# Moving the residual sum of a finished block from VectorE to GpSimd in a deformable convolution

**Profiler page.** One profiled execution on the slowest core, in us unless ns is written; L12 is line 12 of the kernel. 1 busy time (PEld: TensorE's weight loads), 2 busy tenths in 40 slices (PEclk: granted clock), 3 DMA queues, 4 the chain that ended last, 5 costly groups with the idle time before them and its releaser, 6 DMA issues.

```text
span 3199.4 us, 53593 instructions
## 1 busy us (share of the span) xinstructions
PE 3039.7 (95%) x15660; PEld 2474.3 (77%) x15660; DVE 2772.4 (87%) x4851; ACT 2500.9 (78%) x4737; POOL 1680.4 (53%) x1701
## 2 busy tenths in 40 slices
PE   6997898869999999999999999999999999999998
PEld 6997455438888888888888888888888888888888
DVE  6545899969899899999998998999999989989987
ACT  3565677768888888888888888888888888888886
POOL 0001444436656656656666566566566665666652
PEclk9998899989999999999999999999999999999999
DMA  9999999989999999999999999999999999999994
GB/s 319 303 340 304 345 391 386 379 314 404 372 352 357 369 352 363 362 349 370 354 354 372 351 359 369 351 362 361 348 373 354 355 372 350 359 366 352 367 347 175
DMA packets 455894, 1125.96 MB, mean 352 GB/s; under 512 B 42716, under 2 KB 201564, under 8 KB 455696
## 3 DMA queue, kind: packets, MB, share of 16 engines
q0 software_dynamic: 244672, 891.09, 74.7%
q1 hardware_dynamic: 122960, 145.46, 13.3%
q10 hardware_dynamic: 88192, 88.61, 8.0%
HBM read 987.98 MB, written 137.04 MB: 352 GB/s over the span
## 4 chain that ended last, share of the span: by engine, by line
PE 72%; DVE 18%; issue 5%; ACT 3%; DMA 1%; ACTq 1%; DVEq 0%; SPq 0%; POOLq 0%
PE psum_t L1205 51%; PE psum_t L1192 10%; PE psum_t L363 6%; PE psum_t L675 4%; DVE arena L1126 4%; DVE z_sb L1148 3%; DVE val_first L1134 2%; DVE val_lo L1141 2%; ACT val_hi L1090 1%; DVE arena L813 1%; PE psum_t L660 1%; ACTq L270 1%; DVE arena L837 1%; DVE val_lo L485 1%; DVE arena L846 1%
## 5 line engine op out<-in xcount | busy, mean ns | idle before, releaser
L1063 POOL DMA_INDIRECT arena<-table,plan_in x1521 | 1513.5, 995 | 979.9 <-DVE arena L1134 420.4
L1205 PE MATMUL psum_t<-val_hi,w_hi 128*128 128x512 f32 (+2 forms) x3096 | 1239.4, 400 | 0.4 <-ACT z_sb L1099 0.4
L1205 PE MATMUL psum_t<-val_hi,w_lo 128*128 128x512 f32 (+2 forms) x3096 | 1199.2, 387 | 0.0
L1205 PE MATMUL psum_t<-val_lo,w_hi 128*128 128x512 f32 (+2 forms) x3096 | 1196.0, 386 | 0.0
L1076 ACT ACTIVATE psum_t<-arena,plan_in 128x512 f32<-128x512 f32 x1521 | 1044.3, 687 | 160.3 <-DVE arena L1126 146.7
L1126 DVE SCALAR_TENSOR_TENSOR arena<-arena,plan_in,psum_t 128x512 f32<-128x512 f32 x1521 | 1127.4, 741 | 21.5 <-ACT psum_t L1076 21.1
L1205 PEld LDWEIGHTS psum_t<-val_hi,w_hi 128*128 128x128 f32 x3096 | 582.4, 188 | 129.9 <-ACT z_sb L1099 29.1
L1205 PEld LDWEIGHTS psum_t<-val_hi,w_lo 128*128 128x128 f32 x3096 | 581.5, 188 | 120.7
L1205 PEld LDWEIGHTS psum_t<-val_lo,w_hi 128*128 128x128 f32 x3096 | 583.5, 188 | 102.4
L1141 DVE TENSOR_TENSOR val_lo<-psum_t,val_hi 128x1024 fp32r<-128x1024 f32 (+2 forms) x387 | 466.1, 1204 | 226.8 <-ACT val_hi L1090 226.8
L1090 ACT ACTIVATE val_hi<-psum_t 128x1024 fp32r<-128x1024 f32 (+2 forms) x387 | 389.9, 1008 | 279.9 <-PE psum_t L1192 276.1
(11 more groups left out here) (91 smaller groups left out, 2465.4 us busy)
## 6 DMA issues: line engine op xcount, KB each, us to landing
table<-arena ACTq DMA_DIRECT2D x52, 896.0 KB, 9.3
arena<-x SPq DMA_DIRECT2D x90, 512.0 KB, 8.4
table<-arena ACTq DMA_DIRECT2D x52, 768.0 KB, 7.6
out<-arena SPq DMA_DIRECT2D x136, 256.0 KB, 4.7
arena<-x SPq DMA_DIRECT2D x70, 384.0 KB, 6.6
arena<-table,plan_in POOLq DMA_INDIRECT x1521, 6.6
arena<-w POOLq DMA_DIRECT2D x2, 2304.0 KB, 12.6
plan_in<-plan SPq DMA_DIRECT2D x41, 90.0 KB, 5.3
```

What stands on the lines that cost most here:

```text
L1063: nc.gpsimd.indirect_dma_start(landing(r, i)[:, :], None, rows, bass.IndirectOffsetOnAxis(ap=row.bitcast(u32), axis=0))\
L1205: last = nc.tensor.matmul(psum_acc[:, oc, 0:n], a[:, w, oc * P:(oc + 1) * P], b[:, r % 2, kt, 0:n], start=(w == 0 and a is w2_hi and b is ...
```

**Old kernel.**

- median of 3 runs: 3197.85 us (3196.03 to 3198.32)
- profiled execution: 3201.23 us, span 3199.4 us
- PE (TensorE matmul) busy: 3039.7 us (95%)
- DVE (VectorE) busy: 2772.4 us (87%)
- ACT (ScalarE) busy: 2500.9 us (78%)
- POOL (GpSimd) busy: 1680.4 us (53%)
- third stage, an ordinary tap (transposes at 1561.88 and 1568.25 us): 6.37 us
- a gather of the third stage, from issue to landing (median): 6.6 us
- mean granted TensorE clock: 0.982 of full speed
- chain that ended last, by engine: PE 72%, DVE 18%, issue 5%, ACT 3%

**Reference program.**

```python
def _dcnv2(x, w_off, b_off, w, b, k, pad):
    N, C, H, W = x.shape
    P = k * k
    om = lax.conv_general_dilated(x, w_off, (1, 1), [(pad, pad), (pad, pad)])
    om = om + b_off[None, :, None, None]
    oy, ox = (om[:, :P], om[:, P:2 * P])
    mask = jax.nn.sigmoid(om[:, 2 * P:])
    ...
    sy = oy + base_y[None]
    sx = ox + base_x[None]
    val = _bilinear(x, sy, sx) * mask[:, None]
    out = jnp.einsum('ncphw,ocp->nohw', val, w.reshape(w.shape[0], C, P))
    return out + b[None, :, None, None]
...
h = _bn_lrelu(_dcnv2(x, w_off1, b_off1, w1, b1, 1, 0), g1, bb1, m1, v1)
h = _bn_lrelu(_dcnv2(h, w_off2, b_off2, w2, b2, 3, 1), g2, bb2, m2, v2)
return x + h
```

**Change tried.** The residual sum of the four output groups is taken from DVE and issued by GpSimd. It stands there behind the gathers of tap 8, one sum behind each of the four gathers. Since gathers run up to 18 units ahead, that place in GpSimd's order is passed when the other engines are around tap 4 of the same block. The waits (input loaded, leaky step done) and the signal `finished` stay the same, now on GpSimd. The leaky steps keep their places on DVE. GpSimd's steps run on past the last tap, for the last block's residual.

```diff
             EVACUATE = {3: {0: 0, 1: 1, 2: 2, 3: 3}}
             RELU = {3: {2: 0, 3: 1}, 4: {0: 2, 1: 3}}
-            RESIDUAL = {3: {3: 0}, 4: {0: 1, 1: 2, 2: 3}}
+            RESIDUAL = {8: {0: 0, 1: 1, 2: 2, 3: 3}}
...
             def on_gpsimd(pool):
-                def step(it, r):
-                    if r % TAPS == 0:
+                def residual(it, r, oc):
+                    n = tiles_of(r) * P
+                    b = plan_of(r)
+                    if oc == 0:
+                        pool.wait_ge(x_loaded[b], (it + r // ROUND_TAPS + 1) * 32)
+                    pool.wait_ge(activated, super_of(it, r) * KT1 + oc + 1)
+                    nc.gpsimd.tensor_tensor(stage[:, b, oc, 0:n], z_sb[:, oc, 0:n], stage[:, b, oc, 0:n],
+                                            ALU.add).then_inc(finished, 1)
+
+                def gather(it, r, i):
+                    if r % TAPS == 0 and i == 0:
                         pool.wait_ge(plan_loaded[plan_of(r)], (it + r // ROUND_TAPS + 1) * 16)
-                    for i in range(tiles_of(r)):
-                        u = unit(r, i)
-                        if not isinstance(it, int) or u >= GATHERS:
-
-                            pool.wait_ge(sampled, units_to(it, r, i) - GATHERS)
-                        elif u < SLOTS:
-
-                            if u == 0:
-                                for b in range(2):
-                                    for half in range(2):
-                                        pool.wait_ge(table2_written[b][half], FIRST_CHUNKS // 2 * 32)
-                            pool.wait_ge(sampled1, TILES - SLOTS + u + 1)
-                        elif u == SLOTS:
-
+                    u = unit(r, i)
+                    if not isinstance(it, int) or u >= GATHERS:
+
+                        pool.wait_ge(sampled, units_to(it, r, i) - GATHERS)
...
+                    row = plan_in[:, plan_of(r), i, 4 * TAPS + r % TAPS:4 * TAPS + r % TAPS + 1]
+                    nc.gpsimd.indirect_dma_start(
+                        landing(r, i)[:, :], None, rows,
+                        bass.IndirectOffsetOnAxis(ap=row.bitcast(u32), axis=0))\
+                        .then_inc(gathered[slot(r, i)], 16)
+
+                def step(it, r):
+                    for i in range(GROUP_TILES):
+                        if exists(it, r) and i < tiles_of(r):
+                            gather(it, r, i)
+                        ended = r - r % TAPS - 1
+                        if i in RESIDUAL.get(r % TAPS, ()) and exists(it, ended):
+                            residual(it, ended, RESIDUAL[r % TAPS][i])
+
+                position(pool, step, after=9)
...
-                def residual(it, r, oc):
-                    n = tiles_of(r) * P
-                    b = plan_of(r)
-                    if oc == 0:
-                        dve.wait_ge(x_loaded[b], (it + r // ROUND_TAPS + 1) * 32)
-                    dve.wait_ge(activated, super_of(it, r) * KT1 + oc + 1)
-                    nc.vector.tensor_tensor(stage[:, b, oc, 0:n], z_sb[:, oc, 0:n], stage[:, b, oc, 0:n],
-                                            ALU.add).then_inc(finished, 1)
...
-                        for table, op in ((RELU, relu), (RESIDUAL, residual)):
-                            if i in table.get(r % TAPS, ()) and exists(it, ended):
-                                op(it, ended, table[r % TAPS][i])
+                        if i in RELU.get(r % TAPS, ()) and exists(it, ended):
+                            relu(it, ended, RELU[r % TAPS][i])
```

More of the change, by code:

```diff
@@ L1054, in step @@
+                def gather(it, r, i):
+                    if r % TAPS == 0 and i == 0:
+                        pool.wait_ge(plan_loaded[plan_of(r)], (it + r // ROUND_TAPS + 1) * 16)
+                    u = unit(r, i)
+                    if not isinstance(it, int) or u >= GATHERS:
+                        pool.wait_ge(sampled, units_to(it, r, i) - GATHERS)
+                    elif u < SLOTS:
+                        if u == 0:
                             for b in range(2):
                                 for half in range(2):
-                                    pool.wait_ge(table2_written[b][half], len(range(b, CHUNKS, 2)) * 32)
@@ L1057, in step @@
[L1057 to L1066, removed]
@@ L1068, in on_gpsimd @@
-                position(pool, step)
+                                    pool.wait_ge(table2_written[b][half], FIRST_CHUNKS // 2 * 32)
+                        pool.wait_ge(sampled1, TILES - SLOTS + u + 1)
+                    elif u == SLOTS:
+                        for b in range(2):
+                            for half in range(2):
+                                pool.wait_ge(table2_written[b][half], len(range(b, CHUNKS, 2)) * 32)
+                        pool.wait_ge(chain2, PLACES)
+                    rows = table2
@@ new lines, in gather @@
+                    if isinstance(it, int) and u < SLOTS:
+                        rows = table2[0:FIRST_ROWS, :]
+                    pool.sem_inc(gather_cleared, 1)
+                    row = plan_in[:, plan_of(r), i, 4 * TAPS + r % TAPS:4 * TAPS + r % TAPS + 1]
[3 more added lines that the diff above has]
+                        .then_inc(gathered[slot(r, i)], 16)
```

**After the run.** New time over old: 1.0162, so slower.

The changed kernel takes 3249.73 us (median of 8 runs, 3248.42 to 3253.11) against 3198.02 us for the kernel before on the same chip: ratio 1.0162, 95% interval 1.0151 to 1.0173. It is about 52 us slower.

A forecast was written before the change was run, and what follows sets the result against it. TensorE was taken to set the third stage's pace, waiting for DVE at block ends. Sum: 3198 - 34 (waits) - 5 (transposes) + 5 (contention) + 1 (last block) = 3165 us, range 3154 to 3187.

The forecast's parts named there:

- TensorE sets the pace, and DVE makes it wait about 0.82 us at each block's end: Third stage: a tap takes TensorE 6.37 us; at block ends its transposes wait about 0.82 us for DVE's last sum.
- Taking the residual sums off DVE is worth 34 us, and 5 us more from the transposes: Block's end: three sums leaving DVE's path save 1.8 us, ending the wait, 34 us; faster transposes may give another 5 us.
- GpSimd's sum costs about twice DVE's, 1.37 us each, and its gathers are far enough ahead: On GpSimd: sums estimated at twice DVE's 0.686 us, 5.5 us a block; gathers 18 units ahead absorb the delay.
- Memory contention takes back 5 us: In DVE's busiest stretch, GpSimd's sums may stretch DVE's passes through memory contention; 5 us taken back for the run.
- The strongest way to the other side: stretching above the saving, 3223 us: Both engines reading SBUF stretch DVE 2.4 us a block; TensorE waits 0.6 us longer in 42 blocks, 3223 us; slower 0.08.
- 1 us for the last block: At the kernel's end, the last block's residuals, now on GpSimd, were to cost 1 us.

**Why the prediction was wrong.**

It forecast 3165 us, faster, in a range from 3154 to 3187; the kernel takes 3249.73 us, ratio 1.0162 to the 3198.02 us before.

The main cause: GpSimd's residual sum reads SBUF for 1.30 us, and while it does, a DVE pass with two inputs in SBUF stands still. The changed kernel puts four such sums into DVE's busiest stretch, each meets DVE's sum of samples (L1150, the last DVE work before TensorE's transposes), and this grows from 0.48 us to as much as 1.87 us in the block read and 2.1 us elsewhere. TensorE's transposes, which wait for it, then waited 1.56 us at the end of an ordinary block instead of 0.80. In every eighth block they waited 2.6 us, and TensorE's granted clock fell behind that. A block took 59.4 us, every eighth 62.1, against 58.6 before. Over the run DVE's sums of samples take 149 us more, against about 103 us of residual sums taken off DVE (172 at 0.60 us). With the sum left out and all waits kept, the kernel took 3164.95 us; with two memsets in its place, which only write, 3164.53 us; with the same four sums moved beside DVE passes that read PSUM, 3170.32 us (the kernel before took 3203.73 us in that comparison).

Point by point:

- *TensorE sets the pace, and DVE makes it wait about 0.82 us at each block's end.* Right. Without the sum the block went from 58.61 to 57.63 us, 0.98 us less.
- *Taking the residual sums off DVE is worth 34 us, and 5 us more from the transposes.* Right in size: 41 blocks at 0.98 us are 40 us, and the kernel without the sum was 36 us faster. It gave 4 us back at the end of the kernel (14.3 us from the last transposes to the end of the span, against 10.3 before).
- *GpSimd's sum costs about twice DVE's, 1.37 us each, and its gathers are far enough ahead.* Right. It measured 1.296 us in the mean, and ScalarE's waits for gathers were 13.5 us after and 13.1 us before. The stated lead of "nearly three taps" beyond the landing was an understatement: 18 units are 4.5 taps of 6.37 us, which less 6.6 us leaves three and a half. The Trainium skill's page "GPSIMD Engine Reference", section "4.1 Engine selection", gives a GpSimd operation with two inputs about twice VectorE's time; the 1.296 us against 0.686 us here, a ratio of 1.9, agree.
- *Memory contention takes back 5 us.* This step failed. Contention was treated as a light stretching of DVE without a row to size it. It is a standstill: 3.5 us of DVE time in each block. About half of this reached TensorE: an ordinary block took 59.38 us, against 57.63 without the sum, 1.75 us more, and every eighth 4.4 us more. The latter holds 1.6 us of a lower TensorE clock (0.57 of full speed from 1510 to 1514 us), an effect that the prediction did not have at all. Against the kernel without the sum, the standstill and its after-effects cost 0.0275 of 3198 us, 88 us (ratios 1.0162 and 0.9887), so a hoped-for gain of 36 us became a loss of 52 us. The term stood at 5 us.
- *The strongest way to the other side: stretching above the saving, 3223 us.* Right in kind: both engines reading SBUF at once was named as the cause, but with 2.4 us a block instead of 3.5 us, and slower had a chance of only 8%. Its rule, stretching less the 1.8 us saved, does not carry the real numbers either: 3.5 us would make TensorE wait 1.7 us longer, and in an ordinary block it was 0.77 us. The estimate also left out why meetings are nearly certain: a gather waits for a DVE sum of samples, and GpSimd's sum follows it at once, while DVE comes to its next sum of samples every 1.05 us. A read of 1.3 us hardly misses it there: 167 of the 172 met one. Behind the last gather of a tap, where DVE waits and then reads PSUM, 30 of 172 did.
- *1 us for the last block.* Too small: from the last transposes to the end of the span it was 10.3 us before and is 15.7 us now, 5.4 us more.

**What to carry to other kernels.**

Before elementwise work with SBUF inputs goes to GpSimd, list which DVE passes have two SBUF inputs and how long the gaps without one are; here DVE's cycle of 1.05 us had no gap for a sum of 1.3 us, while the 2.7 us around a wait and two passes that read PSUM took it for nothing in full blocks. A free engine's share of busy time (GpSimd 53%) says nothing about this; the order in which the two engines' reads fall does. The test is cheap: leave the operation out, then put in one of the same length that only writes.

**What the runs showed of the hardware that was not expected.**

- A DVE sum of samples held up by a GpSimd read ended 0.28 to 0.30 us after that read ended, 165 times out of 165; its record starts on time, so the standstill shows as a longer DVE instruction (2142 ns at most) and not as a wait. No view of waits names GpSimd for it.
- A DVE pass of 128x256 whose record began 0.27 us ahead of GpSimd's (1623.63 against 1623.90 us) was the one that stood. In the five long blocks it even began about 0.56 us ahead (1500.59 against 1501.14 us), more than the 0.48 us that it lasts alone, and stood all the same. The start in the records does not tell which engine gets to read first.
- A second DVE pass with two inputs in SBUF, the leaky step, stood too where it met a sum: in the kernel with the moved sums one of 128x384 took 1.35 us at 3126.94 us, the next one, alone, 0.55 us.
- TensorE's granted clock fell to 1.2 GHz behind each of the five waits of 2.62 to 2.67 us in full blocks, and stayed at 2.4 GHz behind those of 1.53 to 1.58 us. The fall cost 1.6 us a time.
- GpSimd's memset of 128x512 beside DVE's passes with two SBUF inputs left them at 479 ns in the median.
- After the last transposes, kernels whose GpSimd has work up to the last block took 14.3 us (only waits), 15.2 us (memsets) and 15.7 us (sums) to the end of the span, against 10.3 us before. In the changed kernel, 6.9 us lie between GpSimd's last sum (over at 3241.83 us) and the end, against 2.3 us behind DVE's last residual before. No row shows what runs in them, and it was not tried further.
